# Pairwise field interaction on one Trainium2 core: weights as the stationary operand, pairs and output features on partitions, and host-side layouts in place of transposes

## The chip, the cores and the metric

The kernel runs on one core of a Trainium2 chip. The metric is the time on the device of one execution, in microseconds (us). Layout work that the host does before and after the launch (in numpy) is no part of it.

## The reference

32 fields with 64 features each give 496 pairs (i, j), i < j. For every one of 4096 batch rows and every pair, the vector of field i goes through the pair's own 64 x 64 matrix, and the result is multiplied element by element with the vector of field j. All is float32.

```python
PAIRS = list(combinations(range(32), 2))      # 496
xi = x[:, IDX_I, :]                           # x: (4096, 32, 64)
xj = x[:, IDX_J, :]
out = einsum('bpd,ped->bpe', xi, W) * xj      # W: (496, 64, 64), out: (4096, 496, 64)
```

x has 33.6 MB, W 8.1 MB, the output 520 MB.

## The kernel before, in words

**Tiles.** A tile is 128 batch rows, which lie on the partitions; there are 32 tiles. The first is written out, since w is prepared in it; the next 30 run in a hardware loop on every engine (`Fori`), the last is written out again. Within a tile the output columns (pair, e) are cut into 16 groups of 31 pairs; a group is two chunks, of 16 and 15 pairs, and each chunk has one of three PSUM slots of two banks.

**Exactness.** Matmuls take fp32r operands. A value is split into a high part (the fp32r copy) and a low part (the rest). High and low parts of 64 features fill the 128 rows of the array. `x_t` holds a field twice, once straight and once with its halves exchanged (`CROSSED`), and two matmuls into the same columns give all products of the parts.

**TensorE** (`chunk`, L436 to L469). The stationary operand is the batch tile of one field, `x_t` (128 x 128); the moving one is `w_t`, up to 512 columns wide. A run of pairs with the same first field i is one matmul, cut at banks, so widths vary from 64 to 512 columns: 182 matmuls per tile. Ahead of this, `transpose_fill` (L424) transposes x, field by field, with an identity matrix as stationary operand; ScalarE copies the result from PSUM into `x_t` (`fill_out`, L316). In the first tile `w_transpose` (L411) does the same with w, and ScalarE and VectorE copy it out (`w_out`).

**ScalarE** makes high parts (`x_hi` L312, `w_hi` L298), **GpSimd** low parts (`x_lo` L271, `w_lo` L263).

**VectorE** (`chunk`, L377). It multiplies a run in PSUM by the fields j of the run in `x_rows` (batch rows on partitions, as in DRAM), which are adjacent, and writes into `store_ring`, which has 4 slots of one group (992 KB). Ahead of a group it waits until the slot's last store has landed.

```python
                    dve.wait_ge(stored[store_slot(t, group)], 16 * stores_before(t, group))
                dve.wait_ge(chunk_ready, t * CHUNKS + c + 1)
```

**SP's queue** carries all data. Order: the first x and w loads; in the first tile two w blocks and a store in turn; then per tile 16 stores, each after `chunk_done`, and at the tile's end the load of the x tile after next (1 MB, L213) into the buffer that has come free.

```python
                    for g in range(GROUPS):
                        store(2 * k + 2 - s, g)
                    load_x(2 * k + 4 - s, s)
```

## Time and profile before

| | |
|---|---|
| time, median of 3 runs | 1441.99 us (1441.79 to 1443.14) |
| span of the profiled execution | 1441.0 us |
| TensorE, matmul | 1276.1 us busy, 89% |
| VectorE | 1232.3 us busy, 86% |
| ScalarE, GpSimd | 550.0 us (38%), 205.1 us (14%) |
| DMA | 561.99 MB, mean 390 GB/s |

The profile is that of one execution; its span runs from its first to its last instruction, and its own time and the median differ by 1 us. Busy time of TensorE is wide: matmuls are pipelined and their ends are modelled. "DMA share" is the mean busy share of the core's 16 DMA engines, GB/s what they moved in the stretch. The granted TensorE clock is given as a share of 2.4 GHz.

### The profile page before, as it was taken

The numbers are of one execution on the slowest core, as the hardware profiler recorded it, in microseconds if no ns is written. First come the engines' busy times: TensorE is split into PE (matmuls) and PEld (weight loads), VectorE is DVE, ScalarE is ACT, GpSimd is POOL, SyncE is SP. The second block draws the span as 40 slices with busy tenths as digits, with TensorE's granted clock in tenths as the row PEclk, the third lists the DMA queues.
The fourth block names the chain that finished last, engine by engine and source line by source line (L and its number), as shares of the span: only waits on it lengthen the run. The fifth ranks groups of instructions, "written<-read, shape, count | busy, mean of one in ns | idle before, by whom it ended". The sixth has DMA issues, their size and how long they took to land.

```text
span 1441.0 us, 22668 instructions
## 1 busy us (share of the span) xinstructions
PE 1276.1 (89%) x7064; PEld 1075.1 (75%) x7064; DVE 1232.3 (86%) x1919; ACT 550.0 (38%) x990; POOL 205.1 (14%) x196
## 2 busy tenths in 40 slices
PE   7998988888988889988889888889888899888897
PEld 6777877777877777877778777778777777777785
DVE  5888988888988888988889888889888889888897
ACT  6643432333432334333334323333323343333341
POOL 6611110111110111111111101111101111111110
PEclk9999999999999999999999999999999999999998
DMA  8989999999999999999999999999999999999999
GB/s 281 343 331 416 394 410 397 392 389 395 387 408 397 391 393 390 399 401 388 400 392 389 410 392 389 401 393 389 415 389 386 400 385 401 410 389 391 395 408 373
DMA packets 82959, 561.99 MB, mean 390 GB/s; under 512 B 9216, under 2 KB 9216, under 8 KB 78976
## 3 DMA queue, kind: packets, MB, share of 16 engines
q1 hardware_dynamic: 82944, 561.81, 98.1%
q8 instruction: 7, 0.11, 0.0%
q14 instruction: 8, 0.07, 0.0%
HBM read 41.68 MB, written 520.09 MB: 390 GB/s over the span
## 4 chain that ended last, share of the span: by engine, by line
DVE 36%; DMA 31%; PE 18%; issue 11%; ACT 1%; POOL 1%; DVEq 1%; SPq 0%; ACTq 0%
DVE store_ring L389 36%; DMA out_dram<-store_ring 31%; PE products L465 15%; PE transposes L431 2%; PE products L419 1%; ACT x_t L325 1%; POOL store_ring L268 1%; DMA store_ring<-in_L_rec_W 0%; DVEq L384 0%; ACT store_ring L304 0%; SPq L220 0%; DVE w_t L375 0%; POOL x_split L274 0%; DVEq L383 0%; ACT w_t L310 0%
## 5 line engine op out<-in xcount | busy, mean ns | idle before, releaser
L389 DVE TENSOR_TENSOR store_ring<-products,x_rows 128x1024 f32<-128x1024 f32 (+14 forms) x1888 | 1214.0, 711 | 191.1 <-DMA out_dram<-store_ring 126.3
L465 PE MATMUL products<-w_t,x_t 128*128 128x512 f32 (+7 forms) x5824 | 1189.9, 357 | 127.5 <-DVE store_ring L389 126.6
L465 PEld LDWEIGHTS products<-w_t,x_t 128*128 128x128 f32 x5824 | 960.2, 198 | 315.5 <-DVE store_ring L389 217.0
L325 ACT CAST x_t<-transposes 64x512 fp32r<-64x512 f32 (+3 forms) x768 | 437.7, 570 | 850.6 <-PE transposes L431 844.6
L274 POOL TENSOR_TENSOR x_split<-x_rows,x_split 128x512 f32<-128x512 f32 (+1 forms) x128 | 160.7, 1256 | 1178.1 <-ACT x_split L313 1178.1
L431 PE MATMUL transposes<-identity,x_split 128*128 128x128 f32 x992 | 156.3, 279 | 23.4 <-DVE store_ring L389 16.3
L431 PEld LDWEIGHTS transposes<-identity,x_split 128*128 128x128 f32 x992 | 107.6, 141 | 26.6 <-issue 26.1
L313 ACT CAST x_split<-x_rows 128x512 fp32r<-128x512 f32 (+1 forms) x128 | 77.7, 607 | 5.9 <-DMA x_rows<-in_r_x 2.9
L268 POOL TENSOR_TENSOR store_ring<-store_ring 128x256 f32<-128x256 f32 x62 | 44.0, 736 | 21.6 <-ACT store_ring L304 21.6
L419 PE MATMUL products<-identity,store_ring 128*128 128x128 f32 x248 | 37.4, 288 | 4.5 <-POOL store_ring L268 2.2
L419 PEld LDWEIGHTS products<-identity,store_ring 128*128 128x128 f32 x248 | 28.5, 146 | 14.1 <-POOL store_ring L268 12.1
L375 DVE CAST w_t<-products 128x512 fp32r<-128x512 f32 x31 | 21.1, 682 | 10.3 <-PE products L419 10.3
L310 ACT CAST w_t<-products 128x512 fp32r<-128x512 f32 x31 | 18.2, 586 | 18.4 <-PE products L419 18.4
L304 ACT CAST store_ring<-store_ring 128x256 fp32r<-128x256 f32 x62 | 22.1, 405 | 2.1 <-DMA store_ring<-in_L_rec_W 1.9
L313 ACT ACT_TABLE_LOAD x1 | 1.3, 1283 | 0.7 <-PEq L502 0.7
L260 POOL TENSOR_SCALAR_AFFINE_SELECT identity<-identity 128x128 f32<-128x128 f32 x1 | 0.3, 294 | 0.2 <-POOL identity L258 0.2
L258 POOL MEMSET identity<- 128x128 f32 x1 | 0.2, 205 | 0.3 <-POOLq L502 0.3
L502 POOL MEMSET const-float32-0.0<- 128x1 f32 x1 | 0.1, 99 | 0.2 <-issue 0.2
L502 POOL MEMSET const-bfloat16-1.0<- 128x1 bf16 x1 | 0.1, 102 | 0.0
L502 POOL MEMSET const-uint8-127<- 128x1 uint8 x1 | 0.1, 102 | 0.0
L502 POOL MEMSET const-float32-1.0<- 128x1 f32 x1 | 0.1, 99 | 0.0
## 6 DMA issues: line engine op xcount, KB each, us to landing
out_dram<-store_ring SPq DMA_DIRECT2D x512, 992.0 KB, 7.3
x_rows<-in_r_x SPq DMA_DIRECT2D x31, 1024.0 KB, 10.6
store_ring<-in_L_rec_W SPq DMA_DIRECT2D x31, 256.0 KB, 5.8
x_rows<-in_r_x SPq DMA_DIRECT2D x1, 768.0 KB, 5.8
x_rows<-in_r_x SPq DMA_DIRECT2D x1, 256.0 KB, 4.2
```

The source lines that it names most:

```text
L268: nc.gpsimd.tensor_tensor(split[:, :, 1, :], w_raw_half(h), split[:, :, 0, :], ALU.subtract).then_inc(w_lo_ready, 1)
L274: nc.gpsimd.tensor_tensor(x_split_piece(p, 1), x_rows[:, s, piece(p), :], x_split_piece(p, 0), ALU.subtract).then_inc(x_lo_ready, 1)
L304: nc.scalar.copy(w_split[:, h % W_SPLITS, :, 0, :].bitcast(fp32r), w_raw_half(h)).then_inc(w_hi_ready, 1)
L310: nc.scalar.copy(w_t_half(h), w_bank(h).rearrange("p (r q) -> p q r", q=P)).then_inc(w_odd_out, 1)
L313: nc.scalar.copy(x_split_piece(p, 0).bitcast(fp32r), x_rows[:, s, piece(p), :]).then_inc(x_hi_ready, 1)
L325: last = nc.scalar.copy(x_t[start:start + lanes, slot, way, 0:cols], transposes[source:source + lanes, n % FILL_BANKS, 0:cols])
L375: nc.vector.tensor_copy(w_t_half(h), w_bank(h).rearrange("p (r q) -> p q r", q=P)).then_inc(w_even_out, 1)
L389: last = nc.vector.tensor_tensor(store_ring[:, at:at + count * DIM], products[:, slot, (pair - start) * DIM:(pair - start + count) * DIM], ...
L419: last = nc.tensor.transpose(w_bank(h)[:, r * P:(r + 1) * P], w_split[:, h % W_SPLITS, r, :, :].rearrange("p h d -> p (h d)"), identity[:, :])
L431: last = nc.tensor.transpose(transposes[:, n % FILL_BANKS, f * P:(f + 1) * P], x_split[:, p % PIECE_SLOTS, at, :, :].rearrange("p h d -> p ...
L465: last = nc.tensor.matmul(products[:, slot, at:at + count * DIM], x_t[:, n % FILL_SLOTS, way, f * P:(f + 1) * P], w_t[:, pair * DIM:(pair ...
L502: nc = _bacc.Bacc("TRN2", target_bir_lowering=False, num_devices=1)
```

## The change

The new kernel is another program for the same computation.

- **Layout.** The host puts x and w into the order in which the kernel reads them, and takes the output back out of the kernel's order. x arrives as feature by batch: a *slab* is two fields (128 partitions) by 512 batch rows. w arrives with the input feature d on partitions, its pairs in the order of use. No transpose and no identity matrix are left on the chip, and no `transposes` in PSUM.
- **Blocks.** The stationary operand is now w: a *block* is two pairs (i, j), (i, j') by 64 output features e, so 128 columns of `w_t`; j and j' are the two fields of one slab. The moving operand is field i ("the sender"), 512 batch rows: once its high part on both halves of the partitions (`x_hi`), once its low part (`x_lo`). A tile is 512 batch rows; there are 8, with 248 blocks each.
- **Steps.** `plan()` puts two blocks into a step (two PSUM banks; there are 4 such slots). Per tile 132 steps: 116 "two", 8 "one" with a single block, 8 "inner". An inner step computes one output block, the pairs within four neighbouring fields, from two banks and takes half the partitions of each. VectorE multiplies a "two" step in one operation of 128 x 1024, except for one per tile whose two blocks share a slab.
- **Senders.** There are 31 per tile and 3 slots for them. ScalarE copies the high part to its own half and to the other one, GpSimd subtracts, ScalarE copies the low part to the other half.
- **Stores.** One store is 4 blocks, 1 MiB, contiguous in DRAM; `store_ring` has 6 slots.
- **Loads.** SP issues the first x tile and three w chunks at the start, and afterwards only stores. All other loads are on ScalarE's queue: x in 8 pieces of 512 KB per tile, each after the last step that reads its two slabs, w in chunks of 256 KB in the first tile.
- All loops are written out; no hardware loop is left.

```diff
-        with pe.Fori(1, TILES - 1) as t:
-            for c in range(CHUNKS):
-                chunk(t, c, False)
...
+def plan():
+    straight = {k: [(i, m) for i in (4 * k, 4 * k + 2, 4 * k + 1, 4 * k + 3)
+                    for m in range(i // 2 + 1, SLABS)] for k in range(QUADS)}
...
+    PSUM_SLOTS = 4
+    SENDER_SLOTS = 3
+    STORE_SLOTS = 6
+    STAGE_SLOTS = 3
...
+            def store(t, s):
+                slot = store_slot(t, s)
+                last = max(o for o in range(N_STEPS) if first_block[o] < (s + 1) * STORE_BLOCKS)
+                sp.wait_ge(step_done, t * N_STEPS + last + 1)
+                at = slot * STORE_BLOCKS * COLS
+                sp.dma_start(out_dram[t, s], store_ring[:, at:at + STORE_BLOCKS * COLS]) \
+                    .then_inc(stored[slot], 16)
...
+            def w_hi(c):
+                act.wait_ge(w_loaded[c % STAGE_SLOTS], 16 * (c // STAGE_SLOTS + 1))
+                for h in range(2):
+                    nc.scalar.copy(w_t[half(h), w_cols(c, h)], w_raw[half(h), c % STAGE_SLOTS, :]).then_inc(w_hi_ready, 1)
+                if c and c + STAGE_SLOTS - 1 < CHUNKS:
+                    act.wait_ge(w_lo_ready, 2 * c)
+                    act.dma_start(w_raw[:, (c - 1) % STAGE_SLOTS, :], w_dram[c + STAGE_SLOTS - 1]) \
+                        .then_inc(w_loaded[(c - 1) % STAGE_SLOTS], 16)
+
+            def sender_hi(t, p):
...
+                if at >= SENDER_SLOTS:
+                    tb, pb = divmod(at - SENDER_SLOTS, SENDERS)
+                    act.wait_ge(step_ready, tb * N_STEPS + last_step[pb] + 1)
+                nc.scalar.copy(x_hi[half(h), slot, :], x_t[half(h), m, :]).then_inc(hi_ready, 1)
+                nc.scalar.copy(x_hi[half(1 - h), slot, :], x_t[half(h), m, :])
+
+            def sender_lo(t, p):
...
+                act.wait_ge(lo_ready, at + 1)
+                nc.scalar.copy(x_lo[half(1 - h), slot, :], x_lo[half(h), slot, :].bitcast(fp32)) \
+                    .then_inc(sender_ready, 1)
+
+            def load_x(t, g):
+                act.wait_ge(step_done, (t - 1) * N_STEPS + load_free(g) + 1)
+                act.dma_start(x_slabs(g), x_dram[t, g]).then_inc(x_loaded[g], 16)
...
+            for t in range(1, TILES):
+                for p in range(SENDERS):
+                    sender_hi(t, p)
+                    if p:
+                        sender_lo(t, p - 1)
+                    load_x_behind(t * SENDERS + p)
+                sender_lo(t, SENDERS - 1)
...
+                    last = nc.vector.tensor_tensor(
+                        store_ring[:, at:at + 2 * COLS].rearrange("p (m b) -> p m b", m=2),
+                        products[:, slot, :].rearrange("p (m b) -> p m b", m=2),
+                        x_t[:, slabs[0]:slabs[1] + 1:gap, :], ALU.mult)
...
+            def multiply(t, o, bank, sender, n):
+                slot = (t * N_STEPS + o) % PSUM_SLOTS
+                at = (t * SENDERS + place[sender]) % SENDER_SLOTS
+                for part in (x_hi, x_lo):
+                    last = nc.tensor.matmul(products[:, slot, bank * COLS:(bank + 1) * COLS],
+                                            w_t[:, n * P:(n + 1) * P], part[:, at, :],
+                                            start=part is x_hi, stop=part is x_lo)
+                return last
...
+    x_laid = x[:, fields, :].reshape(tiles, COLS, LOADS, LOAD_SLABS, P).transpose(0, 2, 4, 3, 1)
+    w_laid = w[PAIR_ORDER].reshape(CHUNKS, 2, CHUNK_BLOCKS, DIM, DIM).transpose(0, 1, 4, 2, 3)
```

The instructions at three places. TensorE within a tile of the loop, before: matmuls of several widths, with transposes of x (L431) among them.

```order
L465 MATMUL products<-w_t,x_t 128x512 [waits chunk_done]
L465 MATMUL products<-w_t,x_t 128x512
L465 MATMUL products<-w_t,x_t 128x448 x2
L443 REGISTER_ALU
L465 MATMUL products<-w_t,x_t 128x192 [waits chunk_done]
L465 MATMUL products<-w_t,x_t 128x192
L457 REGISTER_ALU
L428 REGISTER_ALU [waits fill_ready]
L431 MATMUL transposes<-identity,x_split 128x128 [waits x_lo_ready]
L431 MATMUL transposes<-identity,x_split 128x128 x3
L465 MATMUL products<-w_t,x_t 128x320 x2
L465 MATMUL products<-w_t,x_t 128x512 x2
```

The same engine near the end of the first tile, after the change (L362 is the matmul in `multiply`; `step_done` is VectorE's, `sender_ready` ScalarE's):

```order
L362 MATMUL products<-x_hi,w_t 128x512 [waits step_done]
L362 MATMUL products<-x_lo,w_t 128x512
L362 MATMUL products<-x_hi,w_t 128x512 [waits sender_ready,step_done]
L362 MATMUL products<-x_lo,w_t 128x512
L362 MATMUL products<-x_hi,w_t 128x512
L362 MATMUL products<-x_lo,w_t 128x512
L362 MATMUL products<-x_hi,w_t 128x512 [waits step_done]
```

Every matmul has 512 columns; the transposes and their wait on `x_lo_ready` are gone, and a wait for a sender has come.

SP's queue at its start and in the first tile, before:

```order
L213 DMA x_rows<-in_r_x 128x2048
L209 DMA store_ring<-in_L_rec_W 128x512 [waits w_lo_ready] x3
L220 DMA out_dram<-store_ring 128x1984 [waits chunk_done]
L209 DMA store_ring<-in_L_rec_W 128x512 [waits w_lo_ready] x2
L220 DMA out_dram<-store_ring 128x1984 [waits chunk_done]
```

SP's whole queue after the change (L193 and L190 are the first x and w loads, L200 the stores):

```order
L193 DMA x_t<-in_x 128x1024
L190 DMA w_raw<-in_w 128x512 x2
L193 DMA x_t<-in_x 128x1024
L190 DMA w_raw<-in_w 128x512
L193 DMA x_t<-in_x 128x1024 x6
L200 DMA out_laid<-store_ring 128x2048 [waits step_done] x496
```

The loads that stood between the stores have left this queue. They are in ScalarE's, shown here from the last senders of the first tile to the first ones of the second (L262 and L263 copy high parts, L270 a low part, L275 loads two slabs of x):

```order
L262 CAST x_hi<-x_t 64x512 [waits step_ready,x_loaded7]
L263 CAST x_hi<-x_t 64x512
L275 DMA x_t<-in_x 128x1024 [waits step_done]
L270 CAST x_lo<-x_lo 64x512 [waits lo_ready]
L262 CAST x_hi<-x_t 64x512 [waits step_ready]
L263 CAST x_hi<-x_t 64x512
L270 CAST x_lo<-x_lo 64x512 [waits lo_ready]
L262 CAST x_hi<-x_t 64x512 [waits step_ready,x_loaded0]
L263 CAST x_hi<-x_t 64x512
L275 DMA x_t<-in_x 128x1024 [waits step_done]
L262 CAST x_hi<-x_t 64x512 [waits step_ready]
L263 CAST x_hi<-x_t 64x512
```

A load that waits for VectorE now stands ahead of the next sender's copies.

## Rows read from the trace of the kernel before

**Rows 1.** The page: heading, busy times, DMA queues.
```profile
span 1441.0 us, 22668 instructions
PE 1276.1 (89%) x7064; PEld 1075.1 (75%) x7064; DVE 1232.3 (86%) x1919; ACT 550.0 (38%) x990; POOL 205.1 (14%) x196
...
q1 hardware_dynamic: 82944, 561.81, 98.1%
q8 instruction: 7, 0.11, 0.0%
q14 instruction: 8, 0.07, 0.0%
```

**Rows 2.** Windows by stage: us, busy by engine, granted clock, DMA share, GB/s.
```profile
0.00:4.00 4.00, 0.00 (x0) 0.00 (x0) 0.00 (x0) 1.28 (x1) 0.70 (x6) 1.00 0.30 79
4.00:14.00 10.00, 6.59 (x29) 5.56 (x30) 1.71 (x3) 6.47 (x15) 5.88 (x8) 1.00 0.94 363
14.00:50.00 36.00, 33.66 (x221) 27.16 (x220) 28.47 (x39) 26.63 (x63) 25.85 (x35) 1.00 0.91 308
50.00:100.00 50.00, 46.16 (x294) 38.76 (x293) 41.41 (x65) 28.50 (x61) 21.92 (x28) 0.98 0.87 319
100.00:1400.00 1300.00, 1158.72 (x6356) 979.45 (x6355) 1127.89 (x1761) 478.07 (x836) 149.55 (x119) 0.94 0.99 397
1400.00:1441.00 41.00, 30.96 (x172) 24.22 (x170) 32.86 (x54) 8.99 (x16) 1.15 (x1) 0.90 0.91 377
```

**Rows 3.** Windows around two x loads (610 to 617, 653 to 660 us).
```profile
590.00:610.00 20.00, 19.43 (x122) 16.75 (x121) 19.16 (x36) 11.94 (x21) 3.89 (x3) 1.00 1.00 411
610.00:617.00 7.00, 7.00 (x38) 5.57 (x38) 6.67 (x9) 2.21 (x4) 0.00 (x0) 1.00 1.00 325
617.00:627.00 10.00, 5.82 (x18) 4.61 (x17) 5.63 (x7) 0.10 (x1) 1.15 (x1) 0.68 1.01 425
627.00:631.00 4.00, 4.00 (x25) 3.61 (x24) 3.47 (x6) 1.75 (x3) 0.00 (x0) 0.95 0.85 355
...
653.00:660.00 7.00, 7.00 (x39) 5.68 (x39) 7.00 (x10) 1.59 (x3) 0.00 (x0) 1.00 1.01 313
```

**Rows 4.** Waits from 100 to 1400 us: us in total, times, longest.
```profile
DVE store_ring L389 <- DMA out_dram<-store_ring: 124.0, 31, 4.6
```

**Rows 5.** DMA from 50 to 70 us.
```profile
DMA packets 1866, 7.05 MB, mean 353 GB/s; under 512 B 201, under 2 KB 201, under 8 KB 1864
...
store_ring<-in_L_rec_W SPq DMA_DIRECT2D x9, 256.0 KB, 5.8
```

**Rows 6.** TensorE's matmuls by form, 650.5 to 653 us: xcount | busy us, mean ns.
```profile
L465 PE MATMUL products<-w_t,x_t 128*128 128x512 f32 x11 | 2.9, 399 | 0.0
L465 PE MATMUL products<-w_t,x_t 128*128 128x448 f32 x2 | 0.6, 366 | 0.0
```

**Rows 7.** Groups by form over the span, and two rows of VectorE's timeline.
```profile
L465 PEld LDWEIGHTS products<-w_t,x_t 128*128 128x128 f32 x5824 | 960.2, 198 | 315.5 <-DVE store_ring L389 217.0
...
L389 DVE TENSOR_TENSOR store_ring<-products,x_rows 128x1024 f32<-128x1024 f32 x224 | 273.3, 1220 | 146.4 <-DMA out_dram<-store_ring 124.4 <-PE products L465 19.9
...
L325 ACT CAST x_t<-transposes 64x512 fp32r<-64x512 f32 x448 | 260.6, 582 | 5.3
...
L274 POOL TENSOR_TENSOR x_split<-x_rows,x_split 128x512 f32<-128x512 f32 x96 | 124.1, 1293 | 917.2 <-ACT x_split L313 917.2
...
L389 DVE TENSOR_TENSOR store_ring<-products,x_rows 128x576 f32<-128x576 f32 x128 | 95.8, 748 | 0.8 <-PE products L465 0.8
...
23.04 1.22 DVE L389 TENSOR_TENSOR store_ring<-products,x_rows 128x1024 f32<-128x1024 f32 x1 [0.33 <-PE products L465]
24.18 0.68 DVE L375 CAST w_t<-products 128x512 fp32r<-128x512 f32 x1
```

**Rows 8.** DMA issues: queue and kind, xcount, KB each, median us to landing.
```profile
out_dram<-store_ring SPq DMA_DIRECT2D x512, 992.0 KB, 7.3
x_rows<-in_r_x SPq DMA_DIRECT2D x31, 1024.0 KB, 10.6
```

More of the change, by code:

```diff
@@ new lines, in field_interaction_kernel @@
+    N_STEPS = len(STEPS)
+    BANKS = 2
+    PSUM_SLOTS = 4
+    SENDER_SLOTS = 3
+    STORE_SLOTS = 6
+    STAGE_SLOTS = 3
+    HALF_COLS = CHUNK_BLOCKS // 2 * P
+    first_block = []
+    n = 0
+    for step in STEPS:
+        first_block.append(n)
+        n += len(block_pairs(step))
+    step_end = [first_block[o] + len(block_pairs(STEPS[o])) for o in range(N_STEPS)]
+    order = [i for k in range(QUADS) for i in (4 * k, 4 * k + 2, 4 * k + 1, 4 * k + 3) if i < FIELDS - 1]
+    order.sort(key=lambda i: min(o for o, s in enumerate(STEPS) if i in senders(s)))
@@ L496 @@
+            for t in range(TILES):
+                for o in range(N_STEPS):
+                    step(t, o)
 def kernel(**inputs):
```

580 lines of the change are left out of this document (228 added, 352 removed).

## The prediction

> **What bounds the kernel now.** I read the page's shares first. They name two busy engines (TensorE 89%, VectorE 86%), but the DMA queue that carries everything stands at 98.1% of 16 engines' span, for 561.8 MB of data [rows 1]. The reader is to see that no engine of the core has as little room as the DMA engines.
>
> Next the stages. Between 100 and 1400 us the DMA share is 0.99 at 397 GB/s; the losses lie in the first 100 us (79, 363, 308 and 319 GB/s) and in the last 41 us (377) [rows 2]. Then stretches of one tile of the loop: with stores alone the engines move 411 and 425 GB/s; while a 1 MB x load is among the stores 325 and 313 GB/s, although the share stays at 1.00; and some 10 us after the load the share drops to 0.85, since too few stores wait there [rows 3]. The list of waits says why: VectorE waits for a store slot 31 times, 124.0 us in all, once per tile [rows 4]. So the bound is: bytes at the rate of undisturbed stores, plus what loads among stores take away, plus a short starvation per tile.
>
> I check this as a sum against the profiled execution, whose span is 1441.0 us (the median of the three runs, 1441.99, lies 1.0 above it). The rate of stores alone is between 411 and 425; I take 417.5, the value near their middle with which the sum closes. 561.8 MB / 417.5 = 1346. An x load costs 7 x (1 - 325/417.5) = 1.55 us or 7 x (1 - 313/417.5) = 1.75 us per 1.05 MB, so about 1.6 us; 30 of them, 48. The w loads seem to cost the same per byte: from 50 to 70 us nine w loads of 256 KB and the stores ran at 353 GB/s [rows 5], 20 x (1 - 353/417.5) = 3.1 us for 2.36 MB, 1.3 us per MB. I take **1.5 us per MB of load among stores**, for a few large and many small loads alike. Starvation: 4 x (1 - 355/417.5) = 0.6 us, 30 times, 18. The first 100 us lose 3.2 + 1.3 + 9.4 + 11.8 = 26 (each stretch of rows 2 times one minus its rate over 417.5), the last 41 lose 4. Together 1442, against 1441.0.
>
> **The change, part by part.**
>
> *Bytes.* The output is 8 x 62 stores of 1 MiB = 520.1 MB, x is 64 loads of 512 KB, w 31 of 256 KB: the same 561.8 MB. **1346 us stays.** That is by far the largest term, and nothing in the change touches it but the pattern in HBM: a store now writes one contiguous MiB, where it wrote 128 rows of 7.75 KB that lie far apart. No row shows contiguous stores. The bounds are the store rates seen, 425 (1322 us) and 411 (1367 us); I keep 417.5, since x tiles, which are contiguous already, were loaded at 363 GB/s together with small w blocks between 4 and 14 us [rows 2], which speaks for no gain. The Trainium skill, page "HBM Reference", section "Specifications (TRN2)", says that a core streaming alone reaches about 425 GB/s, bounded by its 16 DMA engines; by that figure this term would be 1322 and the sum 1393 instead of 1417. The stretch of 10 us with 425 agrees, that of 20 us with 411 doesn't.
>
> *Program code.* The loops are gone. Of code the queues named "instruction" fetched 15 packets, 0.18 MB [rows 1]. The new program has some 11,000 instructions written out, 3968 matmuls with a weight load each among them, where the old one has 2,700; in proportion, 0.73 MB. Spread over 16 engines that is under 2 us; **I add 2**. All of the additional 0.5 MB on one engine (417.5/16 = 26 GB/s) would be 20 us, the upper bound.
>
> *TensorE.* The columns stay: 3968 x 512 = 2,031,616, which is what 5824 matmuls of mixed widths had. The transposes go (992 + 248). Price of a 512-column matmul: 6528 columns ran within the 2.5 us from 650.5 to 653, or in 2.9 if what reaches over the edges counts whole [rows 6], so 0.20 to 0.23 us per 512 (0.21 is one column per cycle of 2.4 GHz). 3968 times that is 794 to 913 us, far under 1346. The weight loads, 198 ns each and one per matmul as before, lie beside matmuls [rows 7].
>
> *VectorE.* Per tile 115 steps in one operation of 1024 elements, and 26 operations of 512 (8 single blocks, 16 halves of the "inner" steps, 2 of the step whose blocks share a slab). A 1024 operation takes 1220 ns, but the next may start 1.14 us after it [rows 7]; for 512 elements I take 0.61, from 748 ns for 576 less the same overlap and 64 elements. 920 x 1.14 + 208 x 0.61 = 1176 us; with no overlap 920 x 1.22 + 208 x 0.69 = 1266. Before it was 1214. Still below the DMA.
>
> *ScalarE and GpSimd.* 248 senders x 3 copies plus 62 for w at 582 ns = 471 us on ScalarE; 248 + 62 subtractions at 1.29 us = 400 on GpSimd, where 205 were [rows 1, 7]. Both lie beside the rest, but they form a chain with a price at each handover: with 3 sender slots the first sender of a new tile can be copied only after the last step of the old tile, and then come copy 0.58, subtraction 1.29 (beside it three copies, 1.75), and the last copy 0.58: about 3 us with TensorE idle. The last six senders of a tile have 1 to 4 blocks each and add some 5. ScalarE also waits on step_done for an x load, and behind it in its queue stand the copies of the next sender. I put VectorE's standing still at 8 us per tile: 1176 + 56 + 18 for the start = 1250 us, 1340 with the dearer price. Per tile that is 156 to 167 us beside 170 of DMA and more. The six store slots hold up to five waiting MiB, 12.5 us of DMA work, so a stand of 8 us is hidden, and so would be today's starvation: it goes, **0 instead of 18**. If that cover were gone, 56 us would be back on the path.
>
> *x loads.* SP no longer issues them behind stores; ScalarE does, 8 per tile, each as soon as its slabs are free. The last group is freed by the tile's last step and needed 6 steps (7 us) into the next; today a load lands 10.6 us after its issue and a store 7.3 [rows 8]. Half as many bytes, not behind four stores, should take 4 to 7: hidden by the store ring either way. What stays is their cost to the stores: seven tiles of 4.19 MB = 29.4 MB, and 7.3 MB of w, 36.7 x 1.5 = **55 us** (before: 48, and w's share within the first 100 us).
>
> *Start and end.* The first 14 us lose 4.5, as before. The 4.98 MB of first loads end near 14 us. The first store waits for three w chunks on GpSimd (6 x 1.29), one sender (1.29 + 0.58) and two steps, from about 5.5: near 18.5, **4.5 us idle**. After that GpSimd needs 2.6 us per w chunk and 1.3 per sender, the DMA some 6 us for what a chunk brings: no starvation in the first tile, where now 21 us are lost. End: 4, as before.
>
> **Sum:** 1346 + 2 + 4.5 + 4.5 + 55 + 0 + 4 = 1416 us of span, 1417 as a run's time; 1.7% less than now.
>
> **The rivals.**
>
> *Loads among stores become dearer (slower than now).* The place: every DMA engine, when ScalarE's queue holds an x or w load while SP's holds stores. Today both stand in one queue, so a load takes its turn in one block; now the two interleave, and pieces of 4 KB (x) or 2 KB (w) stand between pieces of 8 KB for the whole stretch. If the loss goes with the length of the mixed stretch, it may double, 3 us per MB: 110 instead of 55, span 1471. It decides from 2.2 us per MB on (25 us more). For it: rows 3 show that a mixed stretch is slow while the engines are busy. Against: nine small w loads were no dearer per MB than a large x load. The Trainium skill, page "DMA: Bandwidth & Descriptors", section "Queues, rings and completion order", says that each DMA engine goes round robin between its queues, packet by packet; that would make the interleaving, and no row here can show it, as only one queue carried data.
>
> *Loads become cheap.* If the loss came from order in one queue (the engine standing in a load's latency with stores behind it), the second queue fills it: 0 to 28 instead of 55, span 1361 to 1389.
>
> *An engine of the core becomes the bound.* VectorE at 1.22 and handovers of 20 us rather than 8: 1266 + 140 + 18 = 1424. Or the TensorE clock: now it falls to 1.2 GHz after TensorE stood still for over 4 us (0.68 mean in 617 to 627 us) [rows 3]; in the new kernel TensorE works some 0.9 us of each 1.3 and has no such stand, so I expect 2.4 GHz. If 1.2 GHz held for good, 0.43 us per matmul (twice the price above) would make 1706 us; in a part of the time, 1450 or so.
>
> *All code comes through one DMA engine:* 1416 + 18 = 1434.
>
> **How the numbers follow.** Chances: forecast 0.50; dearer loads 0.17; cheaper loads 0.19; an engine of the core 0.09; code on one engine 0.05. The forecast's own range is 1393 to 1440, from the rates 425 and 411. 8 in 10: from 1368, inside the cheap loads, to 1462, inside the dear ones; below and above lie about 0.1 each. This kernel's runs agree within 0.1%, so 0.2% (3 us) can be told from no change: faster means below 1439, slower above 1445. Faster: 0.46 of the forecast, 0.19, 0.03 and 0.03 of the others, 0.71. Same: 0.06. Slower: 0.17 and the bad ends of the rest, 0.23.
>
> **What would show it.** Right: DMA share 0.99 in all stages after 20 us, store-only stretches at 411 to 425, no dip to 0.85 after a load, VectorE near 1180 us busy and waiting for stores, not for TensorE, in many small waits rather than one of 4 us per tile; 1.5 us lost per MB of load, first store near 18.5 us. Wrong: long rows in which VectorE waits for TensorE or x; a DMA share under 0.97 in the loop; a granted clock under 0.9; or stretches with loads under 300 GB/s for longer than loads and stores of equal size need.

## The result and the profile after

| | before | after |
|---|---|---|
| time, median | 1442.57 us (1441.79 to 1444.57, 4 runs) | **1363.59 us** (1362.76 to 1364.82, 4 runs) |
| ratio to before | | **0.9454**, 95% interval 0.9441 to 0.9468 |
| span of the profiled execution | 1441.0 us | 1360.6 us |

The change takes 79 us, 5.5%. The prediction was 1417, and its range of 8 in 10 went from 1368 to 1462; the time lies below it.

The page of the kernel after, for [rows 1]:

```profile
span 1360.6 us, 12008 instructions
...
PE 1185.2 (87%) x4096; PEld 721.1 (53%) x4096; DVE 1195.8 (88%) x1128; ACT 489.3 (36%) x807; POOL 398.3 (29%) x314
...
q1 hardware_dynamic: 73008, 525.11, 93.1%
q10 hardware_dynamic: 12096, 36.71, 6.8%
q8 instruction: 33, 0.54, 0.1%
q14 instruction: 27, 0.22, 0.0%
```

q1 is SP's queue (525.11 MB are the stores and the first loads), q10 ScalarE's with 36.71 MB. The two add up to 99.9% of the 16 DMA engines' span, where one queue had 98.1% before. No engine of the core is above 88%. Code is 0.76 MB and takes 0.1% of that span.

The windows by stage, for [rows 2]:

```profile
0.00:4.00 4.00, 0.00 (x0) 0.00 (x0) 0.00 (x0) 1.28 (x1) 0.20 (x4) 1.00 0.55 182
4.00:14.00 10.00, 0.00 (x0) 0.00 (x0) 0.00 (x0) 4.93 (x8) 7.79 (x7) 1.00 0.99 371
14.00:50.00 36.00, 34.20 (x123) 22.34 (x124) 31.81 (x30) 18.57 (x30) 23.23 (x19) 1.00 0.88 356
50.00:100.00 50.00, 41.38 (x143) 23.79 (x143) 41.74 (x39) 22.25 (x36) 32.27 (x26) 1.00 1.02 424
100.00:1320.00 1220.00, 1083.56 (x3750) 659.46 (x3749) 1093.75 (x1032) 423.63 (x701) 321.94 (x251) 0.95 1.01 417
1320.00:1361.00 41.00, 26.07 (x84) 15.53 (x82) 28.54 (x30) 18.66 (x31) 12.81 (x10) 0.78 0.93 387
```

The last three numbers of a row are the granted clock, the DMA share and GB/s. The long row is what matters: 417 GB/s, with most of the 29 MB of x loads in it, where rows 2 have 397. The predicted sum had stores alone at 417.5 and 55 us of loss beside that.

Around an x load of 512 KB that ScalarE issued at 664.58 us, for [rows 3]:

```profile
664.00:667.00 3.00, 2.79 (x10) 1.36 (x9) 2.84 (x4) 1.75 (x3) 1.29 (x1) 1.00 1.00 423
667.00:670.00 3.00, 2.30 (x8) 1.30 (x9) 2.85 (x4) 0.52 (x1) 0.00 (x1) 1.00 1.00 385
670.00:673.00 3.00, 2.31 (x11) 1.59 (x10) 2.09 (x4) 1.57 (x4) 1.27 (x1) 1.00 1.03 429
```

Nothing is left of stretches of 7 us at 325 and 313. One window dips to 385, which is 3 x (1 - 385/420) = 0.25 us for 0.52 MB; the loads issued at 620.82 and 645.75 leave the same mark (375 and 382). The deeper dip is at the boundary of two tiles, here the first:

```profile
180.00:190.00 10.00, 6.61 (x20) 4.24 (x20) 6.94 (x8) 7.23 (x12) 4.73 (x4) 0.80 1.02 422
190.00:200.00 10.00, 4.02 (x9) 1.94 (x8) 3.36 (x5) 5.91 (x10) 4.18 (x4) 0.50 1.00 404
200.00:210.00 10.00, 10.00 (x37) 7.75 (x38) 7.71 (x7) 1.96 (x4) 1.28 (x1) 0.84 0.71 292
```

VectorE (the third "busy (x)") is busy for 6.94, 3.36 and 7.71 us of ten each: 12 us of standing. The granted clock is 0.50 in the middle, TensorE's 1.2 GHz level; TensorE had been busy 6.61 us of ten in the window before and is busy 4.02 in this one. The DMA engines live on the ring through the first two windows, and run short only in the third, 0.71. This is the worst boundary: the windows of 20 or 25 us around the six later ones have a share of 0.98 to 1.01. The timeline of ScalarE shows what TensorE waits for (L262 makes the high part of a sender, L270 hands the low part over). The copy at 195.96 has itself waited 2.28 us for TensorE to be done with an old sender, and TensorE then waits until 199.6 for the copy at 199.00:

```profile
193.06 0.62 ACT L270 CAST x_lo<-x_lo 64x512 fp32r<-64x512 f32 x1 [0.74 <-POOL x_lo L231]
195.96 0.62 ACT L262 CAST x_hi<-x_t 64x512 fp32r<-64x512 f32 x1 [2.28 <-PE products L362]
...
199.00 0.62 ACT L270 CAST x_lo<-x_lo 64x512 fp32r<-64x512 f32 x1
```

The waits of the loop, 100 to 1320 us (total, times, longest), for [rows 4]:

```profile
PE products L362 <- ACT x_lo L270: 67.2, 40, 3.9
...
DVE store_ring L341 <- PE products L362: 39.3, 19, 4.6
...
DVE store_ring L341 <- DMA out_laid<-store_ring: 34.6, 69, 2.0
```

Before, VectorE waited for a store slot once per tile, 4 us each. Now these are short waits between full work. The long waits are of another kind: TensorE for senders, and VectorE for TensorE behind it, 39.3 us in this line alone against 34.6 for stores. The prediction had named VectorE waiting for stores and not for TensorE as a sign of being right, and this sign failed.

Groups by form, for [rows 7], and DMA issues, for [rows 8] (in the second fence, xcount, KB each, median us to landing):

```profile
L341 DVE TENSOR_TENSOR store_ring<-products,x_t 128x1024 f32<-128x1024 f32 x920 | 1061.3, 1217 | 106.2 <-PE products L362 58.0
L362 PE MATMUL products<-x_hi,w_t 128*128 128x512 f32 x2048 | 923.9, 451 | 168.9 <-ACT x_lo L270 89.4
L231 POOL TENSOR_TENSOR x_lo<-x_t,x_hi 64x512 fp32r<-64x512 f32 x248 | 318.5, 1284 | 907.1 <-ACT x_hi L262 906.0
L262 ACT CAST x_hi<-x_t 64x512 fp32r<-64x512 f32 x248 | 153.5, 619 | 798.0 <-PE products L362 781.9
```

```profile
out_laid<-store_ring SPq DMA_DIRECT2D x496, 1024.0 KB, 12.2
x_t<-in_x ACTq DMA_DIRECT2D x56, 512.0 KB, 8.8
w_raw<-in_w ACTq DMA_DIRECT2D x28, 256.0 KB, 7.8
```

A store lands after 12.2 us where it took 7.3. That is no slower store: up to five can wait in the queue instead of three (with four slots the same stores land after 7.5 us, in e9 below).

### The profile page after: what moved, and what is told of

It is laid out like the page before. It is cut to its first block, busy times and chain, and to the rows that moved or that the text cites. A ratio compares the mean times of both kernels' runs of the same rounds, so it can differ in the third digit from the quotient of the medians.

```text
span 1360.6 us, 12008 instructions
## 1 busy us (share of the span) xinstructions
PE 1185.2 (87%) x4096; PEld 721.1 (53%) x4096; DVE 1195.8 (88%) x1128; ACT 489.3 (36%) x807; POOL 398.3 (29%) x314
## 3 DMA queue, kind: packets, MB, share of 16 engines
q1 hardware_dynamic: 73008, 525.11, 93.1%
q10 hardware_dynamic: 12096, 36.71, 6.8%
## 4 chain that ended last, share of the span: by engine, by line
DMA 33%; DVE 33%; issue 17%; PE 10%; ACT 5%; POOL 1%; ACTq 0%; DVEq 0%; SPq 0%
DMA out_laid<-store_ring 33%; DVE store_ring L341 28%; PE products L362 10%; DVE store_ring L333 3%; ACT x_hi L262 2%; ACT x_hi L263 2%; ACT x_lo L270 2%; DVE store_ring L337 1%; POOL x_lo L231 1%; POOL w_t L222 1%; DMA w_raw<-in_w 0%; ACTq L275 0%; DVEq L145 0%; ACT w_t L247 0%; SPq L193 0%
## 5 line engine op out<-in xcount | busy, mean ns | idle before, releaser
L341 DVE TENSOR_TENSOR store_ring<-products,x_t 128x1024 f32<-128x1024 f32 x920 | 1061.3, 1217 | 106.2 <-PE products L362 58.0
L362 PE MATMUL products<-x_hi,w_t 128*128 128x512 f32 x2048 | 923.9, 451 | 168.9 <-ACT x_lo L270 89.4
L362 PE MATMUL products<-x_lo,w_t 128*128 128x512 f32 x2048 | 828.4, 405 | 0.0
L362 PEld LDWEIGHTS products<-x_hi,w_t 128*128 128x128 f32 x2048 | 395.7, 193 | 579.8 <-DVE store_ring L341 419.4
L231 POOL TENSOR_TENSOR x_lo<-x_t,x_hi 64x512 fp32r<-64x512 f32 x248 | 318.5, 1284 | 907.1 <-ACT x_hi L262 906.0
L262 ACT CAST x_hi<-x_t 64x512 fp32r<-64x512 f32 x248 | 153.5, 619 | 798.0 <-PE products L362 781.9
L362 PEld LDWEIGHTS products<-x_lo,w_t 128*128 128x128 f32 x2048 | 399.1, 195 | 52.5
L270 ACT CAST x_lo<-x_lo 64x512 fp32r<-64x512 f32 x248 | 152.9, 616 | 46.2 <-POOL x_lo L231 35.5
L263 ACT CAST x_hi<-x_t 64x512 fp32r<-64x512 f32 x248 | 153.3, 618 | 6.1
L333 DVE TENSOR_TENSOR store_ring<-products,x_t 64x512 f32<-64x512 f32 x128 | 87.6, 684 | 10.8 <-PE products L362 9.9
L222 POOL TENSOR_TENSOR w_t<-w_raw,w_t 64x512 fp32r<-64x512 f32 x62 | 79.5, 1283 | 45.7 <-ACT w_t L247 42.8
## 6 DMA issues: line engine op xcount, KB each, us to landing
out_laid<-store_ring SPq DMA_DIRECT2D x496, 1024.0 KB, 12.2
```

Source lines behind the costliest of these rows:

```text
L222: nc.gpsimd.tensor_tensor(w_t[half(1 - h), w_cols(c, h)], w_raw[half(h), c % STAGE_SLOTS, :], w_t[half(h), w_cols(c, h)].bitcast(fp32), AL ...
L231: nc.gpsimd.tensor_tensor(x_lo[half(h), slot, :], x_t[half(h), m, :], x_hi[half(h), slot, :].bitcast(fp32), ALU.subtract).then_inc(lo_read ...
L262: nc.scalar.copy(x_hi[half(h), slot, :], x_t[half(h), m, :]).then_inc(hi_ready, 1)
L263: nc.scalar.copy(x_hi[half(1 - h), slot, :], x_t[half(h), m, :])
L270: nc.scalar.copy(x_lo[half(1 - h), slot, :], x_lo[half(h), slot, :].bitcast(fp32)) \
L333: last = nc.vector.tensor_tensor(store_ring[half(h), at:at + COLS], products[half(h), slot, h * COLS:(h + 1) * COLS], x_t[half(h), slabs[h ...
```

## The experiments

**A note on the measure.** I split the losses of the loop in a few kernels: for every window of 10 us from 100 to 1250 us, 10 x (1 - share / 1.01), where that is above zero, is the time *short of work* (1.01 is what a full window shows), and 10 x (1 - GB/s / 420) less that is lost at a *lower rate with full engines* (420: from 230 us on, the slices of e14, a kernel without loads in its loop, stand at 417 to 421). It is a coarse split, good to a few us. The runs were made in several groups; the kernel before, which was measured again beside each, stood at 1441.3 to 1442.7 us, so differences between groups are good to about 1.5 us.

| kernel | time, us | short of work | lower rate | 
|---|---|---|---|
| before | 1441.3 | 20 | 44 |
| e3: x loads on ScalarE's queue | 1393.2 | 13 | 8 |
| e7: no x loads | 1321.5 | 18 | 9 |
| e5: x loads in halves, SP | 1408.9 | 10 | 29 |
| e12: halves, ScalarE's queue | 1396.7 | 7 | 16 |
| after | 1363.6 | 6 | 3 |
| e1: x loads back on SP | 1390.0 | 25 | 12 |
| e6: the same, 1 MB each | 1380.7 | 15 | 12 |
| e8: no x loads | 1316.4 | 32 | 2 |
| e9: four store slots | 1404.4 | 36 | 10 |
| e10: five sender, five store slots | 1368.9 | 5 | 9 |
| e13: e10, x loads on SP | 1397.5 | 28 | 13 |
| e14: e10 without the x loads | 1290.1 | 3 | 1 |
| e15: e6 with four store slots | 1412.8 | 26 | 28 |
| e16: e1 with four store slots | 1418.0 | 39 | 20 |

My theory after the result: the loads' price (55 us in the sum) belongs to a load that stands *between stores in one queue*, and ScalarE's queue takes it away. Rivals: the contiguous stores did it; the size of the pieces did it.

### The queue alone, in the kernel before (e3)

```diff
-                    load_x(2 * k + 4 - s, s)
...
+                    if n == 2 and not last_tile:
+                        act.wait_ge(chunk_done, t * CHUNKS)
+                        act.dma_start(x_rows[:, 1 - s, :, :].rearrange("p f d -> p (f d)"),
+                                      x_view[bass.ds(t * P + P, P), :]).then_inc(x_loaded[1 - s], 16)
```

> The kernel before with the x loads of tiles 2 to 31 on ScalarE's queue (ahead of the copy of the fourth fill) instead of SP's; stores and w as before. Queue theory: 48 us of load loss and most of the 18 us of starvation go, 1380 to 1400 us. Layout theory: 1435 to 1443 us, with windows of 313 to 325 GB/s still there.

Measured: 1393.17 us, ratio 0.9666 (0.9649 to 0.9682), as the queue theory had it. 30 loads of 1 MB moved to another queue, at the same point of a tile (both kernels issue one within 0.4 us of VectorE's first multiplication of a tile): 48 us. My sum of before had put the same number on them, which is in part chance: in the windows of the split, 36 us of the gain are at the lower rate and 7 are starvation, while the sum had 48 and 18. The windows around a load, first in the kernel before, which issued one at 607.80 us:

```profile
607.00:610.00 3.00, 3.00 (x16) 2.54 (x15) 2.49 (x4) 2.01 (x4) 1.30 (x1) 1.00 0.95 368
610.00:613.00 3.00, 3.00 (x16) 2.37 (x16) 3.00 (x4) 0.00 (x0) 0.00 (x0) 1.00 1.01 283
613.00:616.00 3.00, 3.00 (x18) 2.40 (x17) 3.00 (x5) 1.24 (x3) 0.00 (x0) 1.00 0.99 338
```

and in e3, which issued one at 629.07:

```profile
629.00:632.00 3.00, 3.00 (x17) 2.58 (x15) 2.58 (x3) 1.83 (x4) 1.29 (x1) 1.00 0.95 336
632.00:635.00 3.00, 3.00 (x16) 2.19 (x15) 2.74 (x4) 0.00 (x0) 0.00 (x0) 1.00 1.01 428
635.00:638.00 3.00, 2.73 (x15) 2.03 (x14) 1.58 (x3) 1.08 (x2) 0.00 (x0) 1.00 1.01 424
```

Against 420 GB/s the three windows before lose 0.4 + 1.0 + 0.6 = 1.9 us; those of e3 lose 0.6 in the first and nothing after it. This load leaves one slow window instead of three, and over the whole loop e3 loses no more at a lower rate than e7, which has no x loads (8 and 9 us). The waits of e3 over the span:

```profile
DVE store_ring L389 <- DMA out_dram<-store_ring: 68.0, 64, 2.0
```

126.3 us in 34 waits of up to 4.6 before. So the long waits after a load went with it. Starvation as such did not: the time short of work fell only from 20 to 13 us. The Trainium skill, page "DMA: Bandwidth & Descriptors", section "Rules for kernel authors", says that spreading DMAs over SP, ScalarE and GpSimd doesn't help bandwidth, it only saves issue time. This run differs: the issue of an x load takes 0.35 us on SP's queue before and 0.36 on ScalarE's here, and the time fell by 48. The measurement decides.

### The layout of the stores (e2, e4)

e2 is the changed kernel with stores whose 128 rows lie apart in DRAM; e4 is the kernel before with stores that are contiguous.

```diff
-                sp.dma_start(out_dram[t, s], store_ring[:, at:at + STORE_BLOCKS * COLS]) \
+                sp.dma_start(out_dram[t, :, s, :], store_ring[:, at:at + STORE_BLOCKS * COLS]) \
```

```diff
-                sp.dma_start(out_view[bass.ds(t * P, P), g * GROUP_COLS:(g + 1) * GROUP_COLS],
+                sp.dma_start(out_view[bass.ds(t * (GROUPS * P) + g * P, P), :],
```

> The changed kernel with stores into rows that lie apart (8 KB per partition, 496 KB from row to row) instead of 1 MiB in one piece; queues unchanged, the host sorts it out. Layout theory: the losses of before come back, some 1.5 us per MB of load (55 us) or stores of 411 instead of 425 GB/s (20 to 40 us), so 1385 to 1420 us. Queue theory: within 5 us of 1363.6.

> The kernel before with contiguous stores (992 KB in one piece, rows of 7.75 KB behind one another); queues as before. Layout theory: 1385 to 1410 us. Queue theory: within 5 us of 1442.6.

Measured: e2 1363.46 us against 1363.59, and e4 1441.73 us, ratio 1.0001 (0.9991 to 1.0010). Contiguous or not makes no difference on either side; this rival is out, and the prediction's "no gain" for it was right.

### The queue alone, in the changed kernel (e1, e6)

e1 has the x loads of tiles 1 to 7 on SP's queue, each behind the store after which its slabs are free; w stays on ScalarE's. e6 is the same with `LOAD_SLABS = 4`: 1 MB, pieces of 8 KB.

```diff
+                    for g in range(LOADS):
+                        if t < TILES - 1 and before < load_free(g) <= last:
+                            sp.dma_start(x_slabs(g), x_dram[t + 1, g]).then_inc(x_loaded[g], 16)
```

> The changed kernel with its x loads of tiles 1 to 7 back on SP's queue, each behind the store that ends the use of its slabs; all else as it is, w loads stay with ScalarE. In the changed kernel loads cost the stores hardly anything. Queue theory (a load is cheap because it has a queue of its own): the 29.4 MB lose 1.2 to 1.6 us per MB again, 35 to 45 us, so about 1400 to 1408 us, and windows with an x load fall to some 320 GB/s. Layout theory (cheap because stores are contiguous in HBM now): within 8 us of the changed kernel's 1363.6.

> The changed kernel with x loads on SP's queue (1390 us) and four slabs per load instead of two: 4 loads of 1 MB per tile, 8 KB per partition. Piece theory: 8 KB pieces cost 1.2 us per MB more, 30 us or more, 1420 us and up. Order theory: the loads are freed later and half as many, 1385 to 1400 us.

Measured: e1 1389.98 us (ratio 0.9641, 0.9625 to 0.9657), e6 1380.65 us (0.9580, 0.9564 to 0.9596). The queue is worth 26 us with small loads and 17 us with large ones, so the smaller pieces are the dearer ones here. The direction is that of the queue theory, the size is not: e1 was to come out at 1400 to 1408, and e6 lies under both of its ranges. In e6 a load issued at 601.49 us gives

```profile
604.00:607.00 3.00, 3.00 (x12) 1.72 (x11) 3.00 (x4) 1.33 (x3) 1.29 (x1) 1.00 1.03 423
607.00:610.00 3.00, 2.80 (x10) 1.44 (x9) 3.00 (x3) 0.00 (x0) 0.00 (x0) 1.00 1.02 317
610.00:613.00 3.00, 2.80 (x10) 1.83 (x11) 3.00 (x5) 1.53 (x3) 0.87 (x1) 1.00 0.92 281
```

Windows at 317 and 281 GB/s are back, some 6 us behind the issue; at that moment other stores were ahead of the load in the queue (it lands 13.8 us after its issue in the median, a store 12.0). But the table has two thirds of e1's loss not as a lower rate but as shares below one, at the tiles' boundaries. That left two readings: the queue has a price of its own, or these loads only take away the cover of a handover.

### Pieces of 4 KB in the kernel before (e5, e12)

Each x load is cut in two of 512 KB, on SP's queue (e5) and on ScalarE's (e12).

```diff
-                sp.dma_start(x_rows[:, s, :, :].rearrange("p f d -> p (f d)"),
-                             x_view[bass.ds(t * P, P), :]).then_inc(x_loaded[s], 16)
+                sp.dma_start(x_rows[:, s, 0:16, :].rearrange("p f d -> p (f d)"),
+                             x_view[bass.ds(t * P, P), 0:1024]).then_inc(x_loaded[s], 16)
+                sp.dma_start(x_rows[:, s, 16:32, :].rearrange("p f d -> p (f d)"),
+                             x_view[bass.ds(t * P, P), 1024:2048]).then_inc(x_half_loaded[s], 16)
```

> The kernel before, each 1 MB x load issued by SP as two loads of 512 KB (4 KB per partition each instead of 8 KB), one behind the other on the same queue. Two theories of why a load beside stores was dear there and cheap in the changed kernel on SP's queue too. Piece theory (pieces of 8 KB are dear behind stores, those of 4 KB are not): 1405 to 1420 us. Order theory (the load's place behind four stores in the one queue costs, whatever its pieces): 1438 to 1445 us.

> The kernel before with each x load of tiles 2 to 31 as two loads of 512 KB (4 KB pieces) and both on ScalarE's queue. By the queue alone it fell to 1393, by the halves alone to 1409. Theory 'both remove the same thing, the loss of a load that stands among the stores of one queue': together no more than the better one, 1388 to 1395. Rival 'queue and piece size are two separate prices': the gains add up, 1441 - 48 - 33 = 1360 to 1370.

Measured: e5 1408.93 us (ratio 0.9771, 0.9755 to 0.9788), e12 1396.65 us (0.9683, 0.9666 to 0.9699). e5 lies in the range of the piece theory, and the order theory ("whatever its pieces") is out for this kernel; in the changed kernel e1 and e6 show the opposite order of the sizes. e5 has twice as many loads as well as shorter pieces, and no run separates the two. Halving alone gains 33 us, the queue alone 48, both together 46. They remove the same thing: e12 is nowhere near the rival's 1360 to 1370, and 2 us above the theory's range. Once the loads are on their own queue, smaller pieces gain nothing (e12 is 3 us slower than e3); the next run says the same of the changed kernel.

### 1 MB loads on ScalarE's queue (e11)

`LOAD_SLABS = 4` in the changed kernel.

> The changed kernel with x loads of 1 MB (8 KB pieces, four per tile) on ScalarE's queue instead of 512 KB (4 KB pieces, eight per tile). On SP's queue that size was 9 us faster. Theory 'that came from the number of issues and waits in SP's queue': on ScalarE's queue nothing, 1360 to 1367, or some us more since the last 1 MB group of a tile comes free later. Rival 'a load's price goes by the size of its pieces': a change of 5 to 10 us in the same direction as on SP, 1354 to 1359.

Measured: 1362.55 us (1361.07 to 1363.36), within 0.1% of the changed kernel. Nothing, as the first theory had it.

### What the loads cost in all (e7, e8)

Both leave the x loads of the loop out (tiles 2 to 31 before, tiles 1 to 7 after), so the later tiles compute with x that is already there.

```diff
-                    if 0 <= t < TILES - 1 and free_place[g] == p:
-                        load_x(t + 1, g)
+                    pass
```

> The kernel before without the x loads of tiles 2 to 31: it computes them from the x of tiles 0 and 1, with 31.5 MB less to move. By the prediction's sum: 75 us of bytes, 48 of load loss and 18 of starvation go: 1300 us. If the load loss were no property of the loads, 1365 or so.

> The changed kernel without the x loads of tiles 1 to 7: it computes them from the x of tile 0, with 29.4 MB less to move. Bytes alone are 70 us (at 421 GB/s): if the loads on ScalarE's queue cost the stores next to nothing, 1285 to 1293 us; if they cost 1.5 us per MB, 1250 us.

Measured: e7 1321.50 us (ratio 0.9167, 0.9152 to 0.9182), e8 1316.37 us (0.9129, 0.9114 to 0.9145). In the kernel before, the 31.5 MB cost 120 us; their bytes at 420 GB/s are 75, so 45 come on top, 1.4 us per MB. On ScalarE's queue (e3) the same bytes cost 1393.2 - 1321.5 = 72 us: their bytes and nothing on top. But e7 is no clean zero. It is 21 us above the 1300 that I expected, and the split has 18 us short of work in it although no load is left. VectorE is busy for 94% of its span and hardly ever waits for a slot,

```profile
DVE store_ring L383 <- DMA out_dram<-store_ring: 2.7, 14, 0.6
```

so at times the core, not the DMA engines, sets the pace there. Both prices are too low for that reason, by up to 18 us or 0.6 us per MB (an estimate from the split). What doesn't hang on e7's time is the difference between the queues, 48 us or 1.5 us per MB, and the column of the lower rate: 44 us on SP's queue, 8 on ScalarE's, 9 without loads. 35 us for the 27.6 MB of these windows are 1.3 us per MB.

In the changed kernel 29.4 MB cost only 47 us, less than their bytes (70), and e8 is above both of its expectations. The reason is in one row of e8, the same place as above:

```profile
190.00:210.00 20.00, 16.60 (x60) 12.01 (x60) 15.19 (x16) 6.69 (x11) 5.11 (x4) 0.81 0.67 273
```

Without loads the ring empties sooner, and the standing of TensorE at a boundary is no longer hidden. e8 says nothing about a load's price; for that the handover has to go first.

### The handover and its cover (e9, e10)

e9 is the changed kernel with `STORE_SLOTS = 4` instead of 6. e10 has `SENDER_SLOTS = 5` instead of 3 and `STORE_SLOTS = 5`: two sender slots take as much of SBUF as one store slot (8 KB per partition).

> The changed kernel with 4 store slots instead of 6. Theory 'the ring hides TensorE's handover at a tile's end': the six slots hold up to five waiting MiB (12.5 us of DMA work), four hold three (7.5 us). The stand at a tile's end is some 8 to 14 us per tile for VectorE, so 7 boundaries x 3 to 5 us come onto the path: 1385 to 1400 us, with dips of the DMA rate at every tile boundary. Rival 'the DMA engines are full whatever waits behind them': 1364, nothing.

> The changed kernel with 5 sender slots instead of 3, paid for by one store slot (5 instead of 6). Theory 'what is left above the bytes is the handover of senders at each tile's end': TensorE's stands of up to 4.6 us and the fall of the clock at a boundary go, and the DMA share stays at 1.0 there (it was 0.71 between 200 and 210 us): 7 x 1 to 2 us less, 1350 to 1357 us. Rival 'the store slot was worth more than the sender slots': 1366 to 1380. Rival 'the handover is hidden': 1364.

Measured: e9 1404.44 us (ratio 0.9738, 0.9722 to 0.9754), e10 1368.87 us (0.9492, 0.9476 to 0.9508). Two slots of the ring are worth 41 us (the time is 4 us above the 1400 that I had as the upper end): they do hide the handover. e9 has at the first boundary

```profile
200.00:210.00 10.00, 6.11 (x20) 4.43 (x19) 4.30 (x5) 4.83 (x8) 3.79 (x3) 0.62 0.46 172
```

where six slots had 0.71 and 292 GB/s. The prediction's remark on the loss of all cover ("56 us back on the path") is of that size. e10 does what it should at the boundary,

```profile
190.00:200.00 10.00, 6.54 (x18) 4.79 (x19) 5.74 (x8) 9.01 (x16) 6.84 (x6) 0.66 1.01 424
200.00:210.00 10.00, 9.93 (x42) 7.15 (x40) 9.94 (x11) 2.05 (x4) 1.69 (x2) 1.00 1.01 424
```

and is nevertheless 5 us slower. That is in the range of the rival "the store slot was worth more than the sender slots" (1366 to 1380). The split doesn't show it as lack of work, though: it has 1 us less "short of work" and 5 us more at a lower rate, and I have no run that explains the latter. What is left at the boundary of the changed kernel was worth little, and my expectation of 1350 to 1357 was wrong.

### The price of a load by queue, without the handover (e13, e14)

e13 is e10 with the edit of e1; e14 is e10 with the edit of e8, and leaves out the same loads.

> The changed kernel with x loads on SP's queue (as in e1, 1390 us) and 5 sender slots, 5 store slots (as in e10, 1369 us). Theory 'loads among stores of one queue cost by themselves': the difference to e10 stays that of e1 to the changed kernel, 26 us: 1390 to 1398, with a DMA share of 1.0 at the boundaries and a lower rate there. Rival 'e1 lost by an uncovered handover': without the handover most of it goes, 1369 to 1377.

> The changed kernel without the x loads of tiles 1 to 7 (29.4 MB less) and with 5 sender slots, 5 store slots. This kernel has neither loads nor handover stands in the loop. Theory 'a load on its own queue costs its bytes and no more': 29.4 MB at 420 GB/s are 70 us less than e10, 1299. Rival 'it still costs something beside them, 0.5 us per MB': 15 us more of a difference, 1284. Rival 'it costs less than its bytes, reads beside writes': 1310 and more.

Measured: e13 1397.54 us (ratio 0.9691, 0.9675 to 0.9707), e14 1290.10 us (0.8942, 0.8927 to 0.8957). Against e14, the 29.4 MB cost

- on ScalarE's queue 1368.9 - 1290.1 = 79 us: 70 of bytes, **9 on top, 0.3 us per MB**;
- on SP's queue 1397.5 - 1290.1 = 107 us: 70 of bytes, **37 on top, 1.3 us per MB**.

Between the two, the queue is worth 29 us, no less than in e1 (26), although hardly any handover is left: VectorE waits for TensorE at L345 22.4 us in e13, 17.9 of them at the start, where e1 has 51.0. So the rival "uncovered handover" is out as an account of the 26 us. e14 itself lies between its expectations of 1299 and 1284, which is where the 0.3 comes from. But the expectation of e13 had a share of 1.0 at the boundaries too, and that failed (0.93 from 200 to 210 us, 0.62 from 380 to 390). The waits of e13 over the span:

```profile
DVE store_ring L345 <- DMA out_laid<-store_ring: 86.4, 101, 2.5
DVE store_ring L345 <- DMA x_t<-in_x: 42.3, 14, 4.2
```

VectorE waits for x, two times per tile. A load of e13 lands 12.2 us after its issue, since it stands behind the stores that wait in SP's queue; on ScalarE's queue it takes 9.1 us (e10). So the one queue costs in two ways: full engines at a lower rate (most of it in the kernel before), and loads that come late (most of it in e13). In e1 VectorE waits for x only 4.6 us; its time short of work shows up elsewhere, and no run traces it further. The issue of a load on SP's queue takes 1.25 us in e1, 0.34 on ScalarE's queue in the changed kernel; no run shows what these 0.9 us are worth, and in e3 there was no such difference.

### Does the depth of the ring explain the two faces? (e15, e16)

e6 and e1 with four store slots, the kernel before's number; e9 is the control.

> The changed kernel, x loads of 1 MB on SP's queue (as in e6, 1381 us) and 4 store slots (as in e9, 1404 us). Theory 'a load among stores runs slowly when few stores wait behind it': with four slots the loads cost as they do in the kernel before, 29.4 MB at 1.4 us, 41 us more than e9: 1440 to 1450, and windows of a few us at 320 GB/s with a share of 1.00. Rival 'the depth is not the reason': the 17 us of e6 above the changed kernel, so 1421, no such windows.

> The same with x loads of 512 KB (4 KB pieces). In the kernel before pieces of 4 KB made a load on SP's queue cheaper by about 1 us per MB. Theory 'depth', with that: 10 to 25 us less than the run with 8 KB pieces. Rival 'the depth is not the reason': the 26 us of e1 above e9, 1430, and so more than the run with 8 KB pieces.

Measured: e15 1412.83 us (ratio 0.9790, 0.9767 to 0.9813), e16 1418.03 us (0.9834, 0.9818 to 0.9850): 8 and 14 us more than e9, where the theory wanted 41 (10 to 25 less with small loads) and the rival 17 and 26. Both miss. The slow windows are there in e15, here behind a load issued at 616.98 us,

```profile
620.00:623.00 3.00, 2.77 (x11) 1.51 (x10) 2.90 (x4) 1.02 (x2) 1.22 (x1) 1.00 1.06 320
623.00:626.00 3.00, 2.90 (x10) 1.48 (x10) 2.92 (x3) 0.00 (x0) 0.00 (x0) 1.00 0.96 276
```

but they are in e6, with six slots, too. With four slots the part at a lower rate grows, 28 us with 8 KB pieces and 20 with 4 KB against 10 in e9, in the order that the kernel before shows. With 8 KB pieces the part short of work is 10 us smaller than in e9 (26 for 36), with 4 KB 3 us larger: some of the slow time falls where the DMA engines would have run short anyway. So the depth changes how the loss is divided, and does not bring back the price of the kernel before. Why the same move is worth 48 us there and 8 to 29 here is open.

## Why the prediction was wrong, point by point

**Right.** The bound: DMA engines before and after, with 99.9% of their span now. Two rivals are out with it: an engine of the core as the bound (none is above 88%), and code that costs 18 us more (the whole sum, 2 us for code in it, closes to 2 us below; through how many engines it came, no row shows). Bytes: 562.6 MB / 417.5 = 1347.5 with the code, for 1346 + 2. The layout is worth nothing (e2, e4). VectorE 1195.8 us busy in a predicted 1176 to 1266, ScalarE 489 for 471 (the copies take 619 ns, not 582), GpSimd 398 for 400. The start: each stage's length times one minus its rate over 417.5 gives 2.3 + 1.1 for the first 14 us (4.5 predicted), 5.3 - 0.8 from 14 to 100 us (4.5). The first store was issued at 20.63 us, a little behind the 18.5 predicted:

```profile
20.63 19.32 SPq L200 DMA_DIRECT2D out_laid<-store_ring  x9
```

The end 3.0 (4). The long wait after a load is gone, with many short waits for a store slot in its place; what is short of work now, 6 us in the split, half of it at the first boundary, is the handover's.

**The step that failed: "seven tiles of 4.19 MB = 29.4 MB, and 7.3 MB of w, 36.7 x 1.5 = 55 us".** In the row from 100 to 1320 us the same arithmetic gives 1220 x (1 - 417/417.5) = 1.5 us for loads and starvation together. With this term at 1.5 the predicted sum is 1416 - 55 + 1.5 = 1362.5, against a span of 1360.6. The term was 53 us too large, and the rest of the sum was off by 2.

The price was well read for the kernel before: 1.3 us per MB in the split, 1.4 or more by e7, *on SP's queue*. It was carried over to another queue, where e3 shows no loss of rate and e14 0.3 us per MB. That is the main fault, and e3 shows it without any other change, 48 us. But it isn't all of the 53. Put back on SP's queue in the changed kernel, the x loads, for which the term had 44 us, cost 26 us (e1), 17 as 1 MB loads (e6), 29 with five sender slots (e13). So 1.5 us per MB would have been too dear here on one queue, too, by 15 to 27 us, and for that the runs give no cause (e15, e16). For the term's other 11 us, those of w, there is only the trace of the changed kernel: from 50 to 100 us, nine w chunks and an x load were issued on ScalarE's queue and the engines moved 424 GB/s; rows 5 had charged nine w chunks with 3.1 us. No run puts w back on SP's queue.

The diff said that the loads change queue, and the text even gave that as the reason for the rival "loads become cheap", at whose lower end the result lies (1360.6 for 1361 to 1389); I gave it 0.19. I had taken "a mixed stretch is slow" from rows 3. These rows show a mixed stretch *of one queue*, and it was the condition that counted, not the mixture.

**The rival on the other side, dearer by interleaving, was the opposite of what happened.** With two queues the windows around a load stand at 423, 385 and 429 GB/s, not at 325 for longer. The rule that I had set beside it (round robin, packet by packet) says nothing on price, and no run here shows it by itself.

**Small misses that didn't count.**
- *The stationary rate.* Stores alone run at about 420 GB/s (e14), not 417.5; that is 8 us less for the bytes, and 9 us of price on ScalarE's queue (0.3 us per MB, from e10 and e14) would all but cancel it. In a sum closed on one number such a pair can't be seen. The Trainium skill, page "HBM Reference", section "Specifications (TRN2)", has about 425 GB/s for a core alone; the stage from 50 to 100 us agrees with 424, the loop of e14 with its 420 stays 1% under it.
- *Matmuls.* I had counted 3968, the page has 4096: an inner step computes one block from two banks, so 8 tiles x 8 steps x 2 parts come on top. 0.20 to 0.23 us for 512 columns was right at the full clock, and 0.43 at the lower one: where TensorE catches up after the first boundary, a matmul starts every 0.43 us and then, the clock being back, every 0.23:

```profile
200.75 0.63 PE L362 MATMUL products<-x_hi,w_t 128*128 128x512 f32 x1
201.18 0.63 PE L362 MATMUL products<-x_lo,w_t 128*128 128x512 f32 x1
...
203.70 0.40 PE L362 MATMUL products<-x_hi,w_t 128*128 128x512 f32 x1
203.94 0.39 PE L362 MATMUL products<-x_lo,w_t 128*128 128x512 f32 x1
```

  4096 of them at 0.23 us would be 942 us, and the page has 1185. Part of that is pacing: from 220 to 230 us VectorE is busy for all ten, and TensorE, with 36 matmuls (8.3 us at 0.23), counts as busy for all ten as well.
- *Handover.* VectorE waits for TensorE 39.3 us at L341 in the loop and 33.5 at its other three lines, 10 us per boundary; I had 8. The ring hides nearly all of it, as e9 shows, but at the first boundary not quite (a share of 0.71 for 10 us).
- *Clock.* I expected 2.4 GHz throughout, since TensorE would have no long stand. It has stands of up to 3.9 us at a tile's end, and in windows of 5 us the granted clock falls to 0.50 or 0.51 at six of the seven boundaries of the loop; it is 0.95 over the loop. What that costs no run shows; the 6 us short of work in the split are an upper bound from 100 to 1250 us.
- *Landing of x loads.* 8.8 us, not 4 to 7. They have stores beside them; the eight first loads of the same size, which have only each other and w, land after 3.8 to 11.4 us, so how much of the 8.8 us is the stores' isn't shown. The delay is hidden: the list of waits from 100 to 1320 us has none for x.

## What to carry to other kernels

A price read from a trace holds for the conditions of its rows. Ahead of a term of "so many MB at so much", write down which queue the rows had, what stood behind the load there, and whether the change keeps that; if it doesn't, the price is open from zero up, and that is the width of the range. In a kernel bound by stores, try the loads on a queue that carries no stores before anything else: here moving the one load of each tile gave 3.3% in the kernel before, and the whole rewrite 2.1% more. And when a change takes loads or waits away, look at what they covered: e8 saved less than the bytes it left out, and e7 ran into the core's engines.

## What the hardware showed that I had not expected

- A 1 MB load among stores in one queue makes a stretch of 7 to 9 us in which the 16 DMA engines are busy and move 283 to 368 GB/s; in a queue of its own it leaves one window of 3 us at 336 (1 MB, e3) or 375 to 385 (512 KB, the changed kernel). Against the same kernel with the loads on ScalarE's queue, the store queue cost 1.5 us per MB of load in the kernel before (e3) and 0.3 to 1.0 in variants of the changed one (e1, e6, e13, e15, e16); on top of their bytes, loads on ScalarE's queue cost 0 to 0.3 us per MB (the split of e3 and e7; e10, e14).
- Cutting such a load in two on the same queue gave back 33 of the 48 us in the kernel before (e5) and nothing on a queue of its own (e11, e12); in the changed kernel the smaller loads were the dearer ones on SP's queue (e1, e6; e16, e15). Why the two kernels differ in this is open, and the number of store slots doesn't explain it (e15, e16).
- Whether the rows of a 1 MB store lie together in DRAM or 128 rows of 8 KB apart made no difference (e2, e4).
